# One transformer layer on one core: attention steps written out, maxima by halves, and routing spread through them

## The chip, the core and the metric

The kernel runs on one core of a Trainium2 chip. The core has a matrix engine (PE), a vector engine (DVE), a scalar engine for activations (ACT), a general engine (POOL), a sequencer that issues transfers (SP), 16 DMA engines, and two on-chip memories: SBUF with 128 partitions, and PSUM, into which PE writes. Every engine runs its own stream of instructions in order; semaphores tie the streams together. The metric is the device time of one execution, in microseconds (us).

## What is computed

x is 2 x 1024 tokens of 128 numbers. The layer is attention with 16 heads of 8 numbers each, followed by a mixture of 8 experts, each with its residual. Cut to what matters:

```python
x = x + attention(layernorm(x))
x = x + ffn(layernorm(x))

# attention: q, k, v = x@Wq+bq, ...; q and k rotated by position
bias = rel_bias_table[bucket]                 # by distance, 32 buckets, 128 and more are one
att  = (einsum('bhid,bhjd->bhij', q, k) + bias) / sqrt(8)
att  = softmax(where(causal, att, -inf))
y    = einsum('bhij,bhjd->bhid', att, v) @ Wp + bp

# ffn: softmax over 8 router logits, top 2 experts, each with 512 places
pos  = place of the token in its expert, in token order; keep = pos < 512
buf[e, pos] = x                               # scatter
out_e = (gelu(rms(buf)@Wg[e]) * (rms(buf)@Wu[e])) @ Wd[e] + buf
y    = x + sum over the 2 of w * out_e[pos] * keep
fallback for tokens that were not kept: gelu(fh@fWg) * (fh@fWu) @ fWd + x, fh = rms(x)
```

## The kernel before

**Tiles.** The 2048 tokens are 16 tiles of 128, in four chunks of 512 (CW); batch 0 is chunks 0 and 1. The 32 pairs of batch and head form eight groups (NG) of four heads (HG); groups 0 to 3 belong to batch 0.

**Projection.** For each chunk, PE turns the normalised x (turn_xn, L794), multiplies by Wq and Wk and their permuted copies (L803, L804) and by Wv (L811). DVE applies the rotation (L1137, L1139, L1145). ACT (L654, L659) and POOL (L564, L567) split each float32 product into three bf16 parts. SP stores the parts in DRAM (store_parts, L412) and loads them back, group by group, as stacks of 72 rows (load_stack, L446 to L454): 9 rows of 8 make the products of parts, row 72 on (M_ROW) take the negated row maxima, and the remaining rows up to 128 must be zero. POOL clears both stacks with memsets at the start.

**Two kinds of score.** For each group, S units (s_unit, L827 and L831; 23 a group) compute scores with the query on the partitions, only to find each row's maximum: DVE reduces them from two PSUM slots (L1182). Then unit M turns the maxima, DVE splits them into two bf16 rows (max_rows), and SP puts these into q_stack (L480). Now ST (L899; 12 units of four heads a group) forms the transposed scores with the maximum already subtracted, ACT takes the exponential (L689), POOL masks the diagonal and multiplies by the exponentials of the near biases (L590, L594), and AV (L923) multiplies by the values, with a column of ones that gives the sum. Y turns the result and DVE divides (L1199, L1205).

**Order.** Step s does the S units of group s and the ST and AV of group s-1; AV follows its ST by three units. plan() writes the order of a step by hand: S_AT says before which item each S unit stands, M_AT where M stands. Step 0 has scores alone, with eight FLIP units that turn the bias tables f_all (L931, L704) for POOL. Steps 2 to 7 are a loop of two turns of three steps. In the last step stand no S units; there the routing of batch 0 stands among the ST (TOKENS_AT): A turns the attention's output, B applies Wp and adds x, then layer norm, C and D give the router's logits, X is the exponential, E counts places. After the last AV comes the routing of batch 1 (TOKENS_LAST) with the fallback matmuls F and G. POOL sends each tile's rows to its two experts by indirect transfers (dispatch, L609), 32 in all, span by span (SPANS: two spans of eight tiles). Then come the experts and the sum over them.

**Buffers and queues.** Stacks, copies of the bias tables (b_grp, f_grp) and of the values (v_grp) stand in three buffers. SP issues, in order: x and weights, b_all and f_all, the rows of ones, store_parts(0) and (1), load_stack(0), store_parts(2) and (3), load_stack(1), and then for each step the next stack, f_grp and the maxima. PE's two PSUM slots are taken in turn by S, M, Y, A, B, C, D, E (slot_full, slot_used), and three PSUM banks (ps_st) by ST.

Of the kernel before, what the change touches and what calls it, by code (L numbers as in the profile page):

```python
# [28 lines left out]
VW = 32  # L29
E_NUM, FF, F4, CAP = 8, 256, 64, 512  # L30
STACK_IN = 10 * 16
PART_OUT = 4 * 16
# [23 lines left out]
Y_AT = (10, 4)  # L56
S_AT = [0, 0, 2, 3, 5, 7, 12, 13, 18, 21, 24, 25, 28, 30, 32, 34, 38, 40, 41, 44, 46, 48, 50]
M_AT = 58


# [16 lines left out]
def s_offset(t, k):  # L77
# [10 lines left out]
TOKENS_AT = {0: [("A", 0), ("A", 1)], 1: [("B", 0), ("B", 1)], 6: [("C", 0), ("C", 1)], 7: [("D", 0)],  # L88
             9: [("A", 2), ("X", 0), ("E", 0)], 10: [("NEAR", 10)], 11: [("NEAR", 11), ("B", 2)]}

LAST_NEAR = [10, 11]
N_FLIP = H * 2 * P // 512

TOKENS_LAST = [("A", 3), ("B", 3), ("F", 0), ("F", 1), ("C", 2), ("C", 3), ("D", 1), ("X", 1), ("E", 1),
               ("F", 2), ("F", 3), ("G", 0), ("G", 1), ("G", 2), ("G", 3)]


def exp_plan(last):


    out = []
    for u in range(NU):
        back = -1 if u < AV_LAG else 0
        tile = (u - AV_LAG) % NU
        items = [("ST", u, g) for g in range(HG)]
        av = [("AV", tile, back)]
        if tile == NU - 1 or tile == CH - 1:
            av.append(("EVAC", 1 if tile == NU - 1 else 0, back))
        items[AV_AT[u]:AV_AT[u]] = av
        if u == Y_AT[1]:  # L110
            items.append(("Y", 1, -1))
        if u == Y_AT[0] - 2 * last:
            items.append(("Y", 0, 0))
        out += items
    return out


def plan(prev, do_s, do_t, last):

    out = []  # L120
    for n, item in enumerate(exp_plan(last) + [None]):
        if do_s:
            out += [("S", su) for su in range(len(SUNITS)) if S_AT[su] == n]
            if n == M_AT:
                out.append(("M",))
        if n % 6 == 5 and n // 6 < N_FLIP and not do_t:
            out.append(("FLIP", n // 6))
        if item and do_t and (prev or item[0] == "ST" or item[-1] == 0):
            out.append(item)
        if last and item and item[0] == "ST" and item[2] == HG - 1:  # L130
            out += TOKENS_AT.get(item[1], [])
    if last:
        out += [("AV", t, 0) for t in range(NU - AV_LAG, NU)] + [("EVAC", 1, 0), ("Y", 1, 0)]
# [1411 lines left out]
```

## Time and profile before

| | us |
|---|---|
| median of three runs | 483.75 (483.43 to 488.08) |
| profiled execution | 482.86 |
| its span on the core | 481.1 |
| PE busy | 389.4 (81%) |
| DVE busy | 320.0 (67%) |
| POOL busy | 275.4 (57%) |
| ACT busy | 211.9 (44%) |

The span is what the profile covers, from the first to the last instruction; the profiled execution's own time is 1.76 us longer. Busy shares are means over stages with different limits. So the profile is read by stages: a table of stages gives each engine's busy time in a stretch, the granted clock of PE (1.00 is the higher of its two levels, 2.4 GHz), the busy share of the 16 DMA engines and what they moved. The chain of waits follows the work that ended last back from the end. A group of instructions is one line of the kernel on one engine, with its count, busy time, mean and the idle time ahead of it. Matmuls overlap in PE, so the busy times of its groups add up to more than the time that passed.

### The profile page before, as it was taken

The page shows a single profiled execution, that of the slowest core. Times are in us where ns is not written, and L with a number is a line of the kernel's source. Part 1 is how long each engine was busy: PE and PEld are TensorE (multiplying, and loading weights), DVE is VectorE, ACT ScalarE, POOL GpSimd, SP SyncE. Part 2 cuts the span into 40 slices and gives each one's busy share as a digit, 9 for nine tenths or more (in the row PEclk, how much of TensorE's full clock was granted, in tenths as well). Part 3 has the DMA queues.
Part 4 walks back from the last instruction along what each step waited for, and adds up shares of the span by engine and source line. Part 5 has one row for each costly group of instructions (what it writes and reads, how often), then busy time and mean ns, then how long its engine had stood idle before and what let it go on. Part 6 is the DMA issues. An engine that isn't in the chain of part 4 may idle for free.

```text
span 481.1 us, 8283 instructions
## 1 busy us (share of the span) xinstructions
PE 389.4 (81%) x2440; PEld 187.0 (39%) x2440; DVE 320.0 (67%) x702; ACT 211.9 (44%) x471; POOL 275.4 (57%) x229
## 2 busy tenths in 40 slices
PE   3398397799999999979999999877773677989820
PEld 0154143344444444424444444334333332655520
DVE  3989389676886877837868788495754714565514
ACT  1024212476776767736767676672420200322200
POOL 6637800287857868647578586683473470265650
PEclk9679789899999999999999999997976695999965
DMA  8186981720815947026026000160010012222118
GB/s 235 26 268 131 191 173 33 178 59 2 134 36 184 246 95 134 35 56 119 2 54 114 3 1 1 62 203 2 11 52 28 29 44 72 52 74 76 44 44 262
DMA packets 32561, 42.90 MB, mean 89 GB/s; under 512 B 6044, under 2 KB 26396, under 8 KB 31148
## 3 DMA queue, kind: packets, MB, share of 16 engines
q1 hardware_dynamic: 29334, 35.62, 31.7%
q0 software_dynamic: 2048, 4.11, 2.5%
q10 hardware_dynamic: 1136, 2.65, 1.6%
q8 instruction: 22, 0.36, 0.3%
q14 instruction: 21, 0.16, 0.1%
HBM read 27.61 MB, written 12.75 MB: 84 GB/s over the span
## 4 chain that ended last, share of the span: by engine, by line
PE 63%; DVE 16%; DMA 6%; issue 5%; another core or an unknown queue 4%; ACT 2%; POOL 2%; SPq 1%; ACTq 0%; DVEq 0%; POOLq 0%
PE ps_av L923 14%; PE ps_st L899 13%; PE ps_slot L827 13%; PE ps_slot L831 5%; PE ps_slot L1028 3%; PE ps_st L1018 2%; DVE neg_max L1182 2%; DMA b_grp<-b_all 2%; PE ps_st L1020 1%; PE ps_slot L1010 1%; PE ps_slot L942 1%; DMA bcol<-in_L_attn_bk_dram 1%; PE ps_slot L866 1%; PE ps_st L931 1%
## 5 line engine op out<-in xcount | busy, mean ns | idle before, releaser
L1182 DVE TENSOR_REDUCE neg_max<-ps_slot 128x1 f32<-128x640 f32 (+7 forms) x184 | 175.8, 989 | 47.5 <-PE ps_slot L831 46.3
L689 ACT ACTIVATE probs<-ps_st 128x512 f32<-128x512 f32 (+3 forms) x384 | 164.6, 495 | 88.5 <-PE ps_st L899 85.8
L594 POOL TENSOR_TENSOR probs<-probs,f_grp 128x960 f32<-128x960 f32 (+2 forms) x70 | 133.9, 1917 | 5.3
L827 PE MATMUL ps_slot<-k_stack,q_stack 128*128 128x512 bf16 (+3 forms) x384 | 102.8, 335 | 9.7 <-issue 3.5
L899 PE MATMUL ps_st<-q_stack,k_stack 128*128 128x512 bf16 (+3 forms) x384 | 100.4, 333 | 4.6 <-DMA q_stack<-max_rows 3.0
L590 POOL TENSOR_SCALAR_AFFINE_SELECT probs<-probs 128x512 f32<-128x512 f32 x63 | 40.0, 634 | 103.9 <-ACT probs L689 103.9
L923 PE MATMUL ps_av<-probs,v_grp 128*32 128x512 f32 (+3 forms) x768 | 82.6, 504 | 0.7 <-POOL probs L594 0.4
L831 PE MATMUL ps_slot<-b_grp,flip_b 128*128 128x240 bf16 (+2 forms) x288 | 67.4, 258 | 0.0
L899 PEld LDWEIGHTS ps_st<-q_stack,k_stack 128*128 128x128 bf16 x384 | 34.9, 98 | 66.5 <-ACT probs L689 46.0
L827 PEld LDWEIGHTS ps_slot<-k_stack,q_stack 128*128 128x128 bf16 x384 | 36.1, 100 | 47.4 <-DVE neg_max L1182 14.7
L618 POOL DMA_INDIRECT parts<-probs,e_tok x32 | 31.5, 984 | 37.4 <-DVE probs L1434 30.0
L609 POOL DMA_INDIRECT slots<-f_all,slot_no x32 | 31.8, 994 | 24.4 <-issue 12.2
L831 PEld LDWEIGHTS ps_slot<-b_grp,flip_b 128*128 128x128 bf16 x288 | 29.2, 101 | 16.5 <-issue 2.1
L772 PE MATMUL ps_av<-wide,ones_b 128*128 128x512 bf16 x48 | 19.0, 499 | 16.9 <-issue 8.4
L923 PEld LDWEIGHTS ps_av<-probs,v_grp 128*32 128x32 f32 x768 | 15.4, 108 | 25.2 <-issue 21.7
L737 ACT ACTIVATE probs<-ps_slot 128x512 f32<-128x512 f32 x8 | 4.8, 596 | 36.7 <-PE ps_slot L1010 33.3
L1018 PE MATMUL ps_st<-probs 128*128 128x512 f32 x32 | 17.8, 640 | 3.3 <-ACT probs L737 2.6
L1028 PEld LDWEIGHTS ps_slot<-k_stack,probs 128*128 128x128 f32 x128 | 16.7, 208 | 7.0 <-DVE probs L1423 3.8
L1028 PE MATMUL ps_slot<-k_stack,probs 128*128 (+1 forms) x128 | 17.6, 296 | 2.2 <-DVE probs L1423 2.0
L564 POOL TENSOR_TENSOR probs<-probs 128x512 f32<-128x512 f32 x8 | 9.5, 1191 | 16.6 <-ACT probs L654 16.6
L743 ACT ACTIVATE y_raw<-ps_st 128x512 f32<-128x512 f32 x16 | 9.5, 596 | 21.2 <-PE ps_st L1020 14.2
L772 PEld LDWEIGHTS ps_av<-wide,ones_b 128*128 128x128 bf16 x48 | 4.7, 100 | 29.5 <-issue 28.5
(156 smaller groups left out, 394.9 us busy)
## 6 DMA issues: line engine op xcount, KB each, us to landing
q_stack<-q_parts SPq DMA_DIRECT2D x24, 192.0 KB
f_grp<-f_all SPq DMA_DIRECT2D x6, 512.0 KB, 10.7
slots<-in_c_rows_dram SPq DMA_DIRECT2D x4, 528.0 KB, 6.1
probs<-slots SPq DMA_DIRECT2D x8, 264.0 KB
f_all<-g_vec SPq DMA_DIRECT2D x1, 2048.0 KB, 11.3
k_stack<-k_parts SPq DMA_DIRECT2D x16, 128.0 KB
b_grp<-b_all SPq DMA_DIRECT2D x8, 256.0 KB
parts<-in_c_rows_dram SPq DMA_DIRECT2D x4, 512.0 KB, 9.8
```

The costliest lines, as they stand in the source:

```text
L590: pool.affine_select(out=diag, in_=diag, compare_op=ALU.is_ge, fill=0.0, base=0, pattern=[[0, HG], [1, P]], channel_multiplier=-1).then_in ...
L594: pool.tensor_tensor(pr, pr, f_grp[:, fbuf, :, fo:fo + hi - lo], ALU.mult).then_inc(near_done, 1)
L609: pool.indirect_dma_start(slots[:, :], bass.IndirectOffsetOnAxis(ap=slot_no[:, k, t:t + 1], axis=0), u_rows[:, t, :], None, bounds_check=E ...
L618: pool.indirect_dma_start(parts[:, :], bass.IndirectOffsetOnAxis(ap=e_tok[:, i, j:j + 1], axis=0), e_out[i][:, j, :], None, bounds_check=2 ...
L689: act.activation(probs[:, u % PBUF, g, c0:512], ps_st[:, n % 3, c0:512], ACT.Exp, scale=SCALE).then_inc(exp_done, 1)
L827: pe.matmul(ps_slot[:, slot, o + lo:o + hi], q_stack[:, buf, g, t * P:(t + 1) * P], k_stack[:, buf, g, lo:hi], start=True, stop=(nlo >= nhi))
L831: mm = pe.matmul(ps_slot[:, slot, o + nlo:o + nhi], flip_b[:, :], b_grp[:, buf, g, f0:f0 + nhi - nlo], start=False, stop=True)
L899: pe.matmul(ps_st[:, n % 3, c0:512], k_stack[:, tbuf, g, kt * P:(kt + 1) * P], q_stack[:, tbuf, g, qb * 512 + c0:qb * 512 + 512], start=Tr ...
L923: mm = pe.matmul(ps_av[32 * g:32 * g + VW, c0:512], v_grp[:, vb, kt, g, :], probs[:, u % PBUF, g, c0:512], start=(u in (0, 4)), stop=(u in ...
L1018: pe.matmul(ps_st[:, c, :], wgu[i][:, c * P:(c + 1) * P], slotT[i], start=True, stop=True)
L1028: mm = pe.matmul(ps_slot[:, 1, i * 512 + j * C:i * 512 + (j + 1) * C], gated[i][:, c, j * P:(j + 1) * P], wd_all[:, bass.ds(2 * e + c, 1), ...
L1182: dve.tensor_reduce(neg_max[:, heads[0]:heads[-1] + 1, t], src, AX.X, ALU.max, negate=True).then_inc(slot_used, 1)
```

## The change

Everything in the attention is written out; one list, PLAN, gives the order for all engines, from the first projection to the last dispatch.

- **No loop, tables of places.** The places of S and M units are tables over all groups (S_BEFORE, M_BEFORE: the number of the ST item before which each stands); PSUM slots and banks are numbered from the list (SLOT_NO, ST_NO). The first 13 S units of group 0 stand ahead of any ST, the other ten among group 0's first 13 items, and S of group 1 begins at item 13.
- **Maxima in halves.** neg_max, max_rows and the stacks have halves of 512 tokens. M stands twice a group, one unit after S units 6 and 22, and SP puts each half's maxima in. ST waits for them at its units (0,0) and (1,0).
- **Start.** Layer norm runs on tiles 0 to 7, and tiles 8 to 15 later; ACT normalises chunks 1 to 3 and casts the constants. Only batch 0 is projected ahead of the steps. Each chunk's part of group 0 is stored first and loaded by halves.
- **Second batch in the steps.** Chunks 2 and 3 are projected beside units 13 to 16 and 18 to 21 (group 1), with the rotation's addition on POOL; six of eight FLIPs stand in group 0. SP stores them after the maxima of groups 1 and 2.
- **Zero rows.** The memsets are gone. ACT's queue loads zero rows from a constant (clear_rows): buffer 0 at the start, buffers 1 and 2 after MID(1,1), behind the other twelve heads of f_all and b_all. SP and PE wait for zero_in.
- **Copies.** f_grp, b_grp and v_grp are gone; f_all, b_all and v_all are used in place. AV's weights have 9 columns instead of 32.
- **Routing.** Batch 0's routing is cut into pieces at units 45 to 71 (groups 3 to 5), and eight of its dispatches stand at units 73 to 84. There are three spans of 8, 4 and 4 tiles: the second is routed in the last units and among the last AV, the third after. The fallback F and G stand after all routing. A and C turn into ps_st and ACT evacuates them. In the last group four near products instead of two are DVE's.

```diff
-SPANS = [(0, TPB), (TPB, TT)]
+SPANS = [(0, TPB), (TPB, TPB + CH), (TPB + CH, TT)]
-LAST_NEAR = [10, 11]
+LAST_NEAR = [7, 9, 10, 11]
...
+S_BEFORE = [
+    [0, 0, 0, 0, 0, 0, 0, 0, 0, 0, 0, 0, 0, 2, 3, 4, 4, 7, 8, 8, 11, 12, 13],
+    [13, 16, 16, 16, 16, 16, 18, 20, 23, 24, 24, 27, 28, 28, 31, 32, 34, 36, 38, 41, 43, 47, 50],
...
+M_BEFORE = [(0, 16), (21, 54), (69, 102), (119, 150), (167, 198), (214, 248), (264, 296), (311, 342)]
...
+def batch_two(c, unit):
+    return [(unit, 1, ("PROJ", c, 0)), (unit, 3, ("ADD", c, 0)), (unit + 1, 1, ("HI", c, 0), ("REST", c, 0)),
+            (unit + 1, 3, ("PROJ", c, 1)), (unit + 2, 0, ("MID", c, 0), ("ADD", c, 1)), (unit + 2, 2, ("HI", c, 1)),
+            (unit + 2, 3, ("LO", c, 0), ("REST", c, 1)), (unit + 3, 1, ("MID", c, 1), ("VP", c)),
+            (unit + 3, 3, ("LO", c, 1))]
...
+    *batch_two(2, 13), *batch_two(3, 18),
+    (45, 1, ("A", 0)), (46, 3, ("B", 0)), (47, 1, ("BN", 0, 0)), (47, 3, ("BN", 0, 1)),
...
+LAST = [("DISP", j // 2, j % 2) for j in range(len(DISPATCH_AT), 2 * TPB)] \
+    + [("C", 2), ("AV", NG - 1, NU - 3), ("RI", 1), ("D", 1), ("AV", NG - 1, NU - 2)] + choose(1) \
+    + [("AV", NG - 1, NU - 1), ("EVAC", NG - 1, 1), ("Y", NG - 1, 1), ("PR", 1)] + place(1) \
+    + [("A", 3), ("B", 3), ("BN", 3, 0), ("BN", 3, 1), ("RS", 2, 0), ("RS", 2, 1), ("RS", 2, 2), ("RS", 2, 3)] \
+    + [("U", t) for t in range(TT - CH, TT)] + [("RI", 2), ("C", 3), ("D", 2)] + choose(2) + [("PR", 2)] + place(2)
...
+        def clear_rows(eng, first, n, done):
+            for st, row in ((q_stack, M_ROW), (k_stack, M_ROW + 3)):
+                eng.dma_start(st[row:P, first:first + n, :, :, :].rearrange("p a h b c -> p (a h b c)").bitcast(F32),
+                              bass.AP(tensor=c_ones.tensor, offset=3 * NBUF * HG * T // 2,
+                                      ap=[[0, P - row], [1, n * HG * T // 2]])).then_inc(done, 16)
...
+            store_parts(0, (0,), first_out)
+            sp.wait_ge(first_out, FIRST_OUT)
+            load_products(0, 0, (0,), half_in[0])
+            store_parts(1, (0,), first_out)
+            sp.wait_ge(first_out, 2 * FIRST_OUT)
+            load_products(0, 0, (1,), half_in[1])
+            store_parts(0, (1, 2, 3), parts_out[0])
+            store_parts(1, (1, 2, 3), parts_out[1])
+            put_max(0, 0)
+            for c in range(2):
+                sp.wait_ge(parts_out[c], REST_OUT)
+            sp.wait_ge(zero_in[1], 32)
+            load_stack(1)
+            put_max(0, 1)
+            load_stack(2)
...
-            pool.memset(flat[0], 0.0).then_inc(zeroed, 1)
-            pool.memset(flat[1], 0.0).then_inc(zeroed, 1)
-            pool.memset(v_grp[:, :, :, :, :], 0.0).then_inc(zeroed, 1)
...
+                    if what == ("MID", 1, 1):
+                        act.wait_ge(vec_out, 32)
+                        load_tiles(act, f_all, g_vec, HG, H - HG, factors_rest)
+                        load_tiles(act, b_all, r_vec, HG, H - HG, toep_rest)
+                        clear_rows(act, 1, 2, zero_in[1])
...
+                    elif su == 0:
+                        pe.wait_ge(stack_in[n % NBUF], STACK_IN * fill_of(n))
+                        if n == 1:
+                            pe.wait_ge(zero_in[1], 32)
+                            pe.wait_ge(toep_rest, 16)
```

## Rows read from the trace of the kernel before

**Rows 1.** the span by stages, every engine (columns in the first line)

```profile
core 0: us, PE busy (x) PEld busy (x) DVE busy (x) ACT busy (x) POOL busy (x), PEclk, DMA share, GB/s
...
21.90:45.40 23.50, 20.51 (x68) 11.19 (x69) 20.76 (x57) 7.61 (x13) 11.36 (x9) 0.83 0.72 193
...
59.40:88.50 29.10, 22.92 (x113) 10.61 (x113) 23.55 (x27) 5.19 (x9) 0.80 (x1) 0.91 0.49 121
143.71:174.25 30.54, 30.54 (x242) 13.80 (x245) 23.59 (x30) 21.66 (x52) 21.95 (x17) 1.00 0.76 203
204.81:240.66 35.85, 32.33 (x241) 14.30 (x245) 23.59 (x30) 21.64 (x52) 21.97 (x17) 0.95 0.33 59
308.10:347.30 39.20, 32.28 (x236) 15.45 (x236) 27.34 (x109) 21.22 (x51) 21.84 (x17) 0.91 0.26 83
347.30:398.30 51.00, 31.51 (x132) 16.79 (x128) 22.81 (x117) 7.07 (x9) 29.91 (x31) 0.73 0.11 38
```

**Rows 2.** pieces of the chain of waits, in order of time: start, length

```profile
50.78 8.58 DMA b_grp<-b_all
64.22 0.87 PE ps_st L931 x2
...
86.63 1.88 DMA q_stack<-max_rows
```

**Rows 3.** DVE's time line at the start: start, length, what ran

```profile
13.03 7.77 DVE L1108 TENSOR_SCALAR probs<-x_sb,mv,rstd 128x128 f32<-128x128 f32 x8
```

**Rows 4.** SP's time line, the issues around the first stores

```profile
24.17 1.25 SPq L387 DMA_DIRECT2D f_all<-g_vec  x1
25.47 3.78 SPq L431 DMA_DIRECT2D k_stack<-in_c_ones_dram  x1
35.79 1.77 SPq L412 DMA_DIRECT2D q_parts<-probs  x4
```

**Rows 5.** groups of one step, 113.17 to 143.71: busy us, mean ns, idle before

```profile
L1182 DVE TENSOR_REDUCE neg_max<-ps_slot 128x1 f32<-128x1024 f32 (+7 forms) x24 | 23.3, 1000 | 5.0 <-PE ps_slot L831 4.9
...
L594 POOL TENSOR_TENSOR probs<-probs,f_grp 128x960 f32<-128x960 f32 (+2 forms) x9 | 17.0, 1895 | 0.7
L899 PE MATMUL ps_st<-q_stack,k_stack 128*128 128x512 bf16 (+3 forms) x49 | 12.6, 327 | 0.0
L827 PE MATMUL ps_slot<-k_stack,q_stack 128*128 128x512 bf16 (+3 forms) x48 | 12.4, 327 | 0.0
L923 PE MATMUL ps_av<-probs,v_grp 128*32 128x512 f32 (+3 forms) x100 | 10.9, 503 | 0.0
L831 PE MATMUL ps_slot<-b_grp,flip_b 128*128 128x240 bf16 (+2 forms) x36 | 8.1, 250 | 0.0
```

**Rows 6.** groups of the projection, 21.9 to 45.4

```profile
L803 PE MATMUL ps_slot<-probs,w_attn 128*128 128x512 f32 x14 | 9.4, 757 | 3.0 <-ACT probs L643 3.0
L804 PE MATMUL ps_slot<-probs,w_attn 128*128 128x512 f32 x14 | 8.5, 693 | 0.0
...
L1108 DVE TENSOR_SCALAR probs<-x_sb,mv,rstd 128x128 f32<-128x128 f32 x8 | 2.2, 337 | 0.0
```

**Rows 7.** transfers of the first 60 us: GB/s in 40 slices, one landing

```profile
GB/s 0 110 225 279 230 308 414 311 132 50 5 0 0 0 0 25 85 307 300 336 367 349 371 31 111 207 203 4 64 206 206 49 191 153 120 182 217 163 189 294
...
q_parts<-probs SPq DMA_DIRECT2D x16, 96.0 KB, 2.8
```

**Rows 8.** the page: GB/s in 40 slices of the span

```profile
GB/s 235 26 268 131 191 173 33 178 59 2 134 36 184 246 95 134 35 56 119 2 54 114 3 1 1 62 203 2 11 52 28 29 44 72 52 74 76 44 44 262
```

**Rows 9.** one group of the last step, 301.74 to 347.3

```profile
L1252 DVE TENSOR_SCALAR newton<-mv 128x8 f32<-128x8 f32 x1 | 2.2, 2209 | 0.0
```

**Rows 10.** one group of the tail, 347.3 to 398.3

```profile
L866 PE MATMUL ps_slot<-router,wide 128*128 128x8 f32 x16 | 3.6, 360 | 2.2 <-DVE wide L1234 2.2
```

**Rows 11.** POOL's time line: first and last of the second sixteen dispatches

```profile
377.74 0.98 POOL L609 DMA_INDIRECT slots<-f_all,slot_no  x1 [12.21 <-DVEq L1339]
...
397.29 0.98 POOL L609 DMA_INDIRECT slots<-f_all,slot_no  x1 [0.30 <-issue]
```

More of the change, by code:

```diff
@@ L118, in plan @@
[L118 to L133, printed above, removed]
-    return out
+FALLBACK = [("F", 0), ("F", 1), ("F", 2), ("F", 3), ("G", 0), ("G", 1), ("G", 2), ("G", 3)]
@@ new lines, in score_items @@
+def score_items():
+    out, late = [], []
+    for n in range(NG):
+        for su in range(len(SUNITS)):
+            out.append((S_BEFORE[n][su], ("S", n, su)))
+            late = [(left - 1, m) for left, m in late]
+            if su in M_AT:
+                late.append((M_LATE, ("M", n, M_AT.index(su))))
+            while late and late[0][0] <= 0:
+                m = late.pop(0)[1]
+                out.append((M_BEFORE[m[1]][m[2]], m))
+    return out + [(M_BEFORE[m[1]][m[2]], m) for _, m in late]
@@ new lines, in attention_plan @@
+def attention_plan():
+    out = list(PROLOGUE)
+    scores = score_items()
+    for i, items in enumerate(transposed_items()):
+        while scores and scores[0][0] <= i:
+            out.append(scores.pop(0)[1])
+        out += items
+    return out + LAST
+PLAN = attention_plan()
+ST_NO = {item: i for i, item in enumerate(x for x in PLAN if x[0] in ("ST", "FLIP", "XT", "A", "C"))}
+SLOT_NO = {item: i for i, item in enumerate(x for x in PLAN if x[0] in ("PROJ", "VP", "S", "M", "Y", "B", "D", "E"))}
@@ L483, in _, with stack_rows @@
[L483 to L492 removed]
+            load_tiles(sp, b_all, r_vec, 0, HG, toep_in)
+            load_tiles(sp, f_all, g_vec, 0, HG, factors_in)
+            def stack_rows(stack, buf, row, n, halves):
+                return stack[row:row + n, buf, halves[0]:halves[-1] + 1, :, :].rearrange("p h g t -> p h (g t)")
@@ new lines, in _, with normalise @@
+            act.activation(below_b[:, :], below, ACT.Copy).then_inc(const_b, 1)
+            def normalise(c):
+                for t in range(c * CH, (c + 1) * CH):
+                    act.wait_ge(bias_done, NORM_UNIT[c])
+                    if c >= 2:
+                        act.wait_ge(scores, ST_NO["XT", c - 2] + 1)
+                    act.activation(xn[c % 2][:, t % CH, :], x_sb[:, t, :], ACT.Identity, bias=xn_bias[:, t:t + 1],
+                                   scale=rstd[:, 0, t:t + 1]).then_inc(xn_done, 1)
@@ L976, in _ @@
+            for what in FALLBACK:
                 kind, c = what
@@ new lines, in pieces_of, with find_max @@
+            def pieces_of(b, piece):
+                first, end = SPANS[b]
+                return range(first, end) if end - first <= CH else range(first + piece * CH, first + piece * CH + CH)
+            def find_max(b, piece, k):
+                arr8 = views(b)[2]
+                if piece == 0:
+                    dve.wait_ge(slot_used, k + 1)
+                for t in pieces_of(b, piece):
+                    ins = dve.max(mx8[:, t, :], arr8(LG)[:, t - SPANS[b][0], :])
+                after(ins)
```

1223 lines of the change are left out of this document (637 added, 586 removed), and 14 rows, old and new, of tables (EXTRAS, S_BEFORE).

## The prediction, made before the changed kernel ran

> **What bounds the kernel now.** I read first the table of stages [rows 1]. It shows four kinds of stretch. From 143.71 us on, a step takes 30.54 us and PE is busy for all of it at full clock, beside 23.59 of DVE, 21.66 of ACT and 21.95 of POOL: PE bounds the steps, and nothing taken from another engine shortens them. Ahead of the steps stands a long start: the four chunks are projected, the first stack is awaited until 59.4 [rows 2], and then one step does only scores, 29.10 us with DVE busy for 23.55. The stretch from 204.81 is a step that holds the turn of the loop: 35.85 us, 5.3 more than its neighbours. The last step (308.1 to 347.3) is 39.2 us although it forms no scores, and from 347.3 to 398.3 PE is busy 31.51 of 51.0 us at a clock of 0.73.
>
> The chain of waits then names what ends these stretches [rows 2]: 8.58 us for the transfer of b_grp, which stands last among the loads of the first stack, and 1.88 us for the maxima to come round through max_rows. The time lines of DVE and SP show why the first stack is late: normalising eight tiles takes DVE 7.77 us [rows 3] beside POOL's memsets, and SP's first store starts at 35.79 [rows 4]. The groups of a step give the shares of PE [rows 5]. The two score lines are busy 12.4 + 8.1 = 20.5 of the four lines' 44.0 us. Matmuls overlap, so I scale: 20.5/44.0 of 30.54 is 14.2 us; without Y and M I take 13.7 us for S and 16.8 us for ST, AV and Y together.
>
> **The change, part by part.** The sum is made against the profiled execution's 482.86 us (span 481.1, 1.76 around it); the median of the runs is 483.75.
>
> *Start.* The first turn of x comes at 21.9 now, because all eight tiles are normalised first. With four tiles and no memset beside DVE, 13.03 + 4 x 0.34 = 14.4; the 0.34 is L1108's mean once the memsets are over [rows 6]. From that turn to the first store are 13.9 us (21.9 to 35.79 [rows 4]), so the first store at about 28.3, k's store some 3.3 later, 2.8 to land [rows 7], eight loads at some 0.36 of issue, and 2.8 again: the first half of group 0 stands at about 40 instead of 59.4. The second half follows one chunk (some 6.5 us) later, at 45 to 46, while DVE reduces the seven units of the first half. Sixteen units of the second half at 1.0 us each [rows 5] then end near 62: the scores of group 0 remain bound by DVE. So S of group 1 can start at 62.5 instead of 88.5, which is **-26.0**. Thirteen of the 48 ST of group 0 are done by then, which before began at 88.5: 13/48 x 16.8 = **-4.6**.
>
> *Second batch, beside group 1's ST (units 13 to 21).* Four PROJ, each two records of L803 and two of L804: 2 x 0.757 + 2 x 0.693 = 2.9 us at a clock of 0.83 [rows 1, 6], 2.4 at full clock, less some overlap: 8 to 11.6, I take 8. With eight V matmuls a pair of chunks and two turns of x some 3 more: **+11**. All of it is on PE, so it counts in full. POOL gets two additions and four differences a chunk at some 1.2 us beside its 21.95: about 36, under PE's 30.5 + 11. I cost this at nothing while PE covers it; as the additions bunch in nine units, without that cover it is 1 to 3 us.
>
> *FLIPs* 2 to 7 move from the score step, where DVE hid them, into the steps: 6 x 0.87 [rows 2] = **+5.2**. *The loop's turn* goes: **-5.3** [rows 1]. *Maxima in halves*: a second M in each step, one transposition and its wait of 0.3 us, eight times: **+2.4**; the row of maxima is sent earlier, and in the steps it was covered before.
>
> *Copies* of b, f and v: ACT loses 0.4 us and SP two issues a step, none of which ended a wait in a step. Nothing, while ACT has 9 us of slack a step. The 9-column weights of AV instead of 32 stream the same columns: nothing.
>
> *Routing of batch 0 in pieces.* It leaves the last step. That has no scores and should then run near its ACT floor of 21.7 or PE's 16.8, plus the two near products and A2, B2: 24 instead of 39.2, **-15.2**. What stretched it shows at L1252 [rows 9]: a DVE operation on 128x8 elements took 2.21 us, about a near product of POOL (mean 1.90 [rows 5]). PE's share of the routing is now paid beside groups 3 to 5, where PE is the bound. The last step's 32.28 of PE less 16.8 is 15.5, the bound from above, and holds A2, B2 and cold stretches too; nothing is the one from below; I take half, **+7.7**. DVE has 7 us of slack a step, enough for pieces that run alone, but at 2.2 each for only three: the rest of that risk goes to the range (up to +8).
>
> *Tail.* After the last AV the routing of the second span takes until 377.74, and 16 dispatches at 1.28 us end at 398.3 [rows 11]. The third span has four tiles: 8 dispatches fewer, -10.3; half of the router's 3.6 us [rows 10], -1.8, and as much again for half of the normalising and searching; place(1) and PR(1) stand ahead of A3, some twelve short operations, +2: **-11.9**. The experts (398.3 to 481.1) are unchanged.
>
> The sum: -26.0 - 4.6 + 11 + 5.2 - 5.3 + 2.4 - 15.2 + 7.7 - 11.9 = -36.7, so 446.2 us if no new wait appears.
>
> *Zero rows by DMA.* One does, I expect. Before, POOL cleared the stacks. Now ACT's queue carries, behind MID(1,1), the rest of f and b (2304 KB), 56 rows of q_stack (896 KB) and 53 rows of k_stack (848 KB, 16 KB a row). SP waits for zero_in[1] ahead of load_stack(1) and put_max(0,1); behind that wait stand the second half of group 0's maxima, so PE's ST(0,4), and S(1,0). MID(1,1) comes at about 36.5 (half 1's store). Nothing before shows such a transfer. From below: 262 GB/s over all engines, as in the page's last slice [rows 8], is 4048 KB in 15.5 us, at 52, no wait. From above: if k_stack's rows go through one engine, 848 KB plus its sixteenth of the 3200 KB ahead (200 KB). One engine's pace is between 262/16 = 16.4 GB/s (64 us, landing at 100) and a sixteenth of the fastest slice, 414/16 = 25.9 [rows 7] (40.5 us, at 77). The nearest row is L431, few long rows from the same constant into the same tile: 72 KB held SP 3.78 us [rows 4], 19 GB/s, far nearer to one engine than to all; but it stood behind 2048 KB of f_all, so I take the 25.9. Then nine issues (3.3) and 1.9 to land [rows 2]: PE goes on at 82 instead of 62.5: **+19.5**, and the forecast is **466**.
>
> Of such a transfer's spread the Trainium skill, "DMA: Bandwidth & Descriptors", section "Why a DMA increments its semaphore by 16 and not by 1", says that a DMA uses the largest number of engines up to 16 that divides the slowest dimension of both sides. By that 56 rows take 14 engines and 53, a prime, one; by it the sum is 466, by an even spread 446. No run here shows it yet.
>
> **The rivals.**
>
> *The clears are hidden.* If the rows are spread like other transfers (for it: all slices of DMA at work reach 200 to 400 GB/s [rows 7]; against: L431), zero_in[1] is there at 52, and the time is 446, with 436 to 455 for the sizes of projection, routing and POOL. Chance 0.30.
>
> *One engine at a busy slice's mean pace: slower than before.* At 16.4 GB/s the landing is at 100, PE goes on at 105.6, a wait of 43 us, and the time is 489. It decides from a landing at 95, that is below 17.9 GB/s. For it: the same engine must carry its part of all stores and loads meanwhile. Against: 25.9 in the fastest slice. Chance 0.10. Paces between 18 and 22 give 470 to 482, about as before: 0.08 for the part within 1%.
>
> *ACT is held by issuing.* L431 held its queue 3.78 us for three rows; were it 1.26 us for each of 109 rows, ACT, which evacuates everything PE turns, would stand still. Even 20 us of it would undo the gain left at 466. Against: the issue of all 2048 KB of f_all held SP 1.25 [rows 4]. Chance 0.04.
>
> *Pieces of routing meet POOL.* DVE's some 80 small operations in groups 3 to 5 take 2.2 us, as L1252 did [rows 9], whenever they meet a product; DVE becomes the bound of those steps: up to +8 on any of the cases above. Chance 0.06 as what decides (470 to 473).
>
> **The numbers.** Forecast 466 with 0.42 (its own range 456 to 474); hidden clears 0.30; a slower engine 0.18; ACT held 0.04; routing 0.06. One per cent is about what a measurement of this kernel can tell from no change. Faster by more than that: 0.42 + 0.30 + 0.06 + 0.02 = 0.80; within it 0.07; slower 0.10 + 0.03 = 0.13. The range leaves out the slow engine's case and the best of the hidden case: 438 to 482.
>
> **What would show it.** On PE's waits: one long wait at S(1,0) or ST(0,4) whose releaser is a DMA, 77 to 82 us in; without it the clears were hidden. The first score matmul near 40. The stretch of group 1 about 41 us, those of groups 3 to 5 about 33, PE busy throughout; a wait for DVE neg_max there would mean the routing's pieces. The last step 24 us with no 2-us operations of DVE. Dispatches: the last eight alone behind the routing, ending some 38 us after the last AV. It is wrong if group 0 is later than 50, if POOL ends the waits of AV in group 1, or if the last step stays above 30.

## The result, and the profile after

| | before | after |
|---|---|---|
| median of runs, us | 484.40 (482.28 to 488.08) | 528.77 (527.52 to 529.97) |
| ratio, with its interval | | 1.0907 (1.0876 to 1.0938) |
| span of the profiled execution, us | 481.1 | 527.2 |

The change makes the kernel 44 us slower; the forecast was 466, on the other side. Where some runs of a kernel were in a slower state, medians and ranges here are of the others. Four views show where the time goes. First the table of stages of the changed kernel: at 37.30 SP issues the first store, at 67.60 the first score matmul runs, at 94.30 the first one of group 0's second half, and from 151.21 on each boundary is the moment at which a group's last output leaves ps_av.

```profile
core 0: us, PE busy (x) PEld busy (x) DVE busy (x) ACT busy (x) POOL busy (x), PEclk, DMA share, GB/s
...
37.30:67.60 30.30, 5.34 (x13) 2.10 (x13) 1.40 (x7) 4.26 (x10) 4.49 (x1) 0.61 0.65 176
67.60:94.30 26.70, 6.21 (x32) 3.17 (x32) 6.26 (x7) 0.00 (x0) 0.00 (x0) 0.63 0.31 86
94.30:151.21 56.91, 53.44 (x332) 23.13 (x333) 42.12 (x52) 29.88 (x67) 25.02 (x20) 0.93 0.27 45
151.21:197.61 46.40, 41.57 (x275) 17.85 (x274) 30.88 (x48) 25.84 (x59) 35.85 (x30) 1.00 0.30 62
197.61:229.46 31.85, 31.09 (x240) 13.24 (x239) 23.73 (x32) 21.81 (x51) 21.96 (x19) 1.00 0.23 39
...
262.86:303.07 40.21, 34.16 (x256) 14.70 (x255) 36.30 (x63) 23.67 (x55) 24.86 (x19) 1.00 0.17 31
303.07:341.67 38.60, 33.95 (x260) 14.75 (x258) 33.03 (x81) 21.93 (x53) 19.52 (x16) 1.00 0.19 33
...
374.28:404.35 30.07, 24.06 (x166) 9.12 (x165) 12.05 (x55) 18.50 (x46) 20.61 (x18) 0.92 0.41 126
404.35:527.20 122.85, 80.35 (x360) 46.74 (x360) 61.91 (x260) 19.45 (x33) 47.03 (x48) 0.81 0.22 68
```

From 37.3 to 94.3 PE is busy 11.55 of 57 us, and every other engine less. Groups 4 and 5 (from 262.86) take 8.4 and 6.8 us more than group 2 (from 197.61), with DVE busy for most of them. Cut in the same way, the kernel before ends group 0 at 124.87, its groups 1 to 7 take 223.8 and the rest 132.5. The difference of 46.1 us between the spans is thus +26.3 up to the end of group 0, +29.4 in groups 1 to 7 (253.1) and -9.6 in the tail (122.85).

The chain of waits of the changed kernel names what ends the long start (start, length):

```profile
6.30 20.65 SPq L516
...
37.83 8.28 DMA k_parts<-part_all
49.52 27.09 DMA k_parts<-part_all
79.21 15.07 DMA k_stack<-k_parts
...
154.01 1.27 POOL token_rows L662
156.02 1.16 POOL token_rows L668
157.84 2.22 POOL probs L695
160.06 1.24 POOL token_rows L662
```

SP's time line has the same from the side of the issuing queue (start, length, what):

```profile
6.30 20.65 SPq L516 DMA_DIRECT2D router<-in_L_ffn_Wr_dram  x1
...
37.28 0.50 SPq L512 DMA_DIRECT2D q_parts<-part_all  x1
37.83 0.49 SPq L512 DMA_DIRECT2D k_parts<-part_all  x1
...
49.52 0.42 SPq L512 DMA_DIRECT2D k_parts<-part_all  x1
76.63 0.31 SPq L549 DMA_DIRECT2D q_stack<-q_parts  x1
...
83.86 7.56 SPq L512 DMA_DIRECT2D k_parts<-part_all  x3
```

The router is 4 KB, and SP is held 20.65 us in issuing it; the issue begins 0.7 us after ACT's queue had issued the first clear of k_stack (424 KB, 53 rows). So the first store leaves at 37.28, where 35.79 stood before [rows 4] and 28.3 was forecast. Half 1's store of k then lands after 27.09 us, where a store took 2.8 [rows 7], and a load of 64 KB behind it after 15.07. The transfers of 0 to 115 us show what runs meanwhile (40 slices of 2.9 us):

```profile
GB/s 48 255 255 393 159 99 24 27 24 31 38 72 1 191 370 362 327 171 198 142 28 26 26 25 30 24 41 172 225 131 36 82 52 22 135 108 121 58 0 0
```

Twice, from 17 to 29 us and from 57 to 75, the whole core moves 24 to 31 GB/s: the pace of one engine that the prediction took from the fastest slice (25.9). The table of stages, cut out of the second of these stretches, gives the share of the DMA engines, which is that of one in sixteen (0.0625):

```profile
58.00:74.00 16.00, 5.81 (x31) 3.16 (x32) 4.34 (x6) 0.00 (x0) 0.00 (x0) 0.57 0.06 27
```

### The profile page after: what moved, and what is told of

It reads as the page before. It is cut to its first block, busy times and chain, and to the rows that moved or that the text cites. A ratio compares the mean times of both kernels' runs of the same rounds, so it can differ in the third digit from the quotient of the medians.

```text
span 527.2 us, 7341 instructions
## 1 busy us (share of the span) xinstructions
PE 393.6 (75%) x2461; PEld 180.7 (34%) x2461; DVE 320.8 (61%) x764; ACT 219.4 (42%) x485; POOL 261.7 (50%) x226
## 4 chain that ended last, share of the span: by engine, by line
PE 47%; DVE 15%; DMA 12%; SPq 7%; POOL 7%; issue 6%; ACT 3%; another core or an unknown queue 2%; DVEq 0%; POOLq 0%; ACTq 0%
PE ps_av L1043 10%; PE ps_slot L934 9%; PE ps_st L1014 8%; DVE neg_max L1261 7%; DMA k_parts<-part_all 7%; SPq L516 4%; PE ps_slot L938 3%; POOL probs L695 3%; DMA k_stack<-k_parts 3%; PE ps_av L879 2%; PE ps_st L1116 2%; ACT probs L824 2%; PE ps_slot L1126 2%; PE ps_slot L1108 1%
## 5 line engine op out<-in xcount | busy, mean ns | idle before, releaser
L824 ACT ACTIVATE probs<-ps_st 128x512 f32<-128x512 f32 (+3 forms) x384 | 167.8, 494 | 146.2 <-PE ps_st L1014 140.4
L695 POOL TENSOR_TENSOR probs<-probs,f_all 128x960 f32<-128x960 f32 (+2 forms) x68 | 129.4, 1902 | 10.7 <-ACT probs L824 5.6
L1014 PE MATMUL ps_st<-q_stack,k_stack 128*128 128x512 bf16 (+3 forms) x384 | 103.4, 330 | 5.3 <-ACT probs L824 4.6
L692 POOL TENSOR_SCALAR_AFFINE_SELECT probs<-probs 128x512 f32<-128x512 f32 x61 | 38.8, 636 | 123.8 <-ACT probs L824 123.5
L1043 PE MATMUL ps_av<-probs,v_all 128*9 128x512 f32 (+3 forms) x768 | 81.1, 496 | 2.0 <-POOL probs L695 1.6
L938 PE MATMUL ps_slot<-b_all,flip_b 128*128 128x240 bf16 (+2 forms) x288 | 67.3, 258 | 0.0
L728 POOL DMA_INDIRECT parts<-probs,e_tok x32 | 31.4, 981 | 44.8 <-DVE probs L1587 36.5
L700 POOL DMA_INDIRECT slots<-token_rows,slot_no x32 | 32.4, 1012 | 27.1 <-DVEq L1461 19.1
L938 PEld LDWEIGHTS ps_slot<-b_all,flip_b 128*128 128x128 bf16 x288 | 29.0, 101 | 14.7 <-issue 1.8
L879 PE MATMUL ps_av<-wide,ones_b 128*128 128x512 bf16 x48 | 16.5, 425 | 8.3 <-ACT below_b L753 8.2
L1022 PE MATMUL ps_st<-f_all,wide 128*128 128x512 f32 x16 | 9.9, 717 | 15.9 <-DMA f_all<-g_vec 15.6
L1043 PEld LDWEIGHTS ps_av<-probs,v_all 128*9 128x9 f32 x768 | 11.6, 89 | 25.3 <-issue 17.6
L1126 PE MATMUL ps_slot<-k_stack,probs 128*128 (+1 forms) x128 | 17.3, 292 | 3.7 <-DVE probs L1576 3.7
L850 ACT ACTIVATE y_raw<-ps_st 128x512 f32<-128x512 f32 x16 | 9.5, 596 | 20.7 <-PE ps_st L1118 11.7
L668 POOL TENSOR_TENSOR token_rows<-token_rows,part_all 128x512 f32<-128x512 f32 x8 | 9.2, 1156 | 16.4 <-ACT part_all L776 16.4
```

Source lines behind the costliest of these rows:

```text
L692: pool.affine_select(out=diag, in_=diag, compare_op=ALU.is_ge, fill=0.0, base=0, pattern=[[0, HG], [1, P]], channel_multiplier=-1).then_in ...
L695: pool.tensor_tensor(pr, pr, f_of[:, n % (H // HG), :, fo:fo + hi - lo], ALU.mult).then_inc(near_done, 1)
L700: pool.indirect_dma_start(slots[:, :], bass.IndirectOffsetOnAxis(ap=slot_no[:, k, t:t + 1], axis=0), u_rows[:, t, :], None, bounds_check=E ...
L728: pool.indirect_dma_start(parts[:, :], bass.IndirectOffsetOnAxis(ap=e_tok[:, i, j:j + 1], axis=0), e_out[i][:, j, :], None, bounds_check=2 ...
L824: act.activation(probs[:, u % PBUF, g, c0:512], ps_st[:, ST_NO[what] % 3, c0:512], ACT.Exp, scale=SCALE).then_inc(exp_done, 1)
L938: mm = pe.matmul(ps_slot[:, slot, o + nlo:o + nhi], flip_b[:, :], b_of[:, n % (H // HG), g, f0:f0 + nhi - nlo], start=False, stop=True)
```

## The experiments

They ran on four chips, on which the kernel before took 485.0 to 489.4 us; so ratios, and lengths within a trace, are compared first. Five of the kernels ran several times and have an interval; the other seven ran once and are read by their traces. Four kernels take up the clears. The rival theories: it is the one engine; it is the bytes; it is something else at the start.

**Both clears on many engines.** The 53 rows of k_stack are loaded as 5 and 48.

```diff
+SPLIT = (1, 2)
...
-            for st, row in ((q_stack, M_ROW), (k_stack, M_ROW + 3)):
...
+            pieces = [(q_stack, M_ROW, P), (k_stack, M_ROW + 3, P)]
+            if n in SPLIT:
+                pieces = [(q_stack, M_ROW, P), (k_stack, M_ROW + 3, M_ROW + 8), (k_stack, M_ROW + 8, P)]
+            for st, row, end in pieces:
```

> Both zero loads of k_stack's 53 rows are issued as 5 + 48 rows, with the same bytes. Theory 'one engine': the late start comes only from the 53-row transfers, which hold one DMA engine and everything that has a share on it. Then the router's issue (20.65 us in the changed kernel) is under 1 us, the first score matmul comes at about 42 instead of 67.65, no wait of 15 us or more for k_stack<-k_parts remains, S of group 1 begins at about 65 instead of 113, and the time is 478 to 484. Rival 'bytes': the zero rows are long and many, and 2.6 MB more traffic at the start delays the stores whatever way it is spread: the first scores stay after 60 and the time above 515. The steps themselves (46.4, 31.9, 33.4, 40.2, 38.6, 32.6, 30.1 us from group 1 on) should stay as they are under both.

498.34 us (495.45 to 499.34), ratio 1.017 (1.0102 to 1.0238): the span is 30.6 us shorter, but 478 to 484 was expected. Two other signs missed as well: the issue of the router still holds SP for 7.39 us, where under 1 was expected, and S of group 1 begins at 80.15, not at 65. The PE time line of this kernel has two waits (in brackets the idle time before, and its releaser):

```profile
41.51 0.29 PE L938 MATMUL ps_slot<-k_stack,q_stack 128*128 128x128 bf16 x1 [7.17 <-DMA k_stack<-k_parts]
...
62.65 0.61 PE L938 MATMUL ps_slot<-k_stack,q_stack 128*128 128x512 bf16 x1 [14.58 <-DMA k_stack<-k_parts]
```

The first half is there at 41.5 (forecast: 40). The second half still comes late, and now because of the bytes, as this kernel's table of stages shows:

```profile
core 0: us, PE busy (x) PEld busy (x) DVE busy (x) ACT busy (x) POOL busy (x), PEclk, DMA share, GB/s
...
41.50:62.65 21.15, 5.99 (x32) 3.11 (x33) 6.26 (x7) 4.15 (x10) 4.49 (x1) 0.66 0.99 209
```

All 16 DMA engines are busy for 0.99 of the stretch, where the changed kernel had 0.65 and 0.31 at 176 and 86 GB/s.

**Only the first clear split, only the second.** The same edit, with SPLIT = (1,) (n = 1, buffer 0) or (2,) (n = 2, buffers 1 and 2).

> Only the zero load of buffer 0 (424 KB, at the start) is issued as 5 + 48 rows; that of buffers 1 and 2 stays at 53 rows. By 'one engine' the first store moves from 37.3 to about 28, and the second zero load, issued at about 35, still delays the second half of group 0 and the stacks by some 30 us: time about 517. By 'bytes' no change: 528.

> Only the zero load of buffers 1 and 2 is issued as 5 + 48 rows; that of buffer 0 stays at 53 rows. By 'one engine' the router's issue still holds SP for some 20 us and the first store stays at 37, but the second half of group 0 lands at about 52 instead of 94, S of group 1 begins at about 72, and the time is about 488. By 'bytes' 528.

Split first: 518.62, span 517.0, as expected (517); split second: 507.34, span 505.7. Group 0 ends at 140.67 and 128.88, against 151.21 with neither and 118.52 with both: 10.5 and 22.3 us for one alone and 32.7 for both. So each clear costs its own share, nearly independent of the other, with the same bytes in all four kernels. With the first alone split, PE's time line shows almost the wait that was forecast:

```profile
41.02 0.29 PE L938 MATMUL ps_slot<-k_stack,q_stack 128*128 128x128 bf16 x1 [6.46 <-DMA k_stack<-k_parts]
...
63.00 0.61 PE L938 MATMUL ps_slot<-k_stack,q_stack 128*128 128x512 bf16 x1 [15.06 <-DMA k_stack<-k_parts]
...
88.90 1.04 PE L1018 MATMUL ps_st<-q_stack,k_stack 128*128 128x512 bf16 x2 [19.18 <-DMA q_stack<-max_rows]
```

A wait of 19.18 us at the first ST (forecast 19.5), until 88.9 instead of 82. But what it waits for is not zero_in[1]: it is the first half's maxima, so that the two lengths agree is chance. On SP's time line of the same kernel their issue is over at 72.8, and the next issue, behind the wait for zero_in[1], comes at 88.57, with the end of the long transfer:

```profile
52.19 13.46 SPq L516 DMA_DIRECT2D k_parts<-part_all  x3
65.70 7.12 SPq L573 DMA_DIRECT2D q_stack<-max_rows  x2
88.57 0.32 SPq L553 DMA_DIRECT2D q_stack<-q_parts  x1
```

The expectation for the second split alone, 488, was 19 too low: it took no account of the bytes.

**No zero loads at all.** POOL clears the rows with memsets, as before, and SP and PE wait for those.

```diff
-                eng.dma_start(st[row:P, first:first + n, :, :, :]...)
+            for st in (q_stack, k_stack):
+                eng.memset(st[0:P, first:first + n, :, :, :]..., 0.0).then_inc(done, 1)
```

> The zero rows are written by POOL's memsets again (buffer 0 first of all, buffers 1 and 2 after the weights are rearranged); no zero rows are loaded. Theory 'bytes, too': with the spread of e1_both the start still carried 2.6 MB of zero rows, and its second half of group 0 waited 14.58 us for k_stack<-k_parts while the DMA engines were 0.99 busy (41.5 to 62.65). Without these bytes that wait is under 6 us, the second half of group 0 starts at about 50, and the kernel is 10 to 15 us faster than e1_both. Rival 'the f and b tables': the 2304 KB of f_all and b_all behind the same point are enough to fill the engines, and the gain over e1_both is under 4 us. Second rival: POOL's memsets beside DVE's layer norm cost what they save, and the first scores come after 45 instead of 41.5.

485.31 us (483.28 to 487.49), ratio 1.0003 (0.9966 to 1.0039). On PE the long waits are gone:

```profile
41.21 0.29 PE L935 MATMUL ps_slot<-k_stack,q_stack 128*128 128x128 bf16 x1 [8.04 <-DMA k_stack<-k_parts]
...
49.83 0.61 PE L935 MATMUL ps_slot<-k_stack,q_stack 128*128 128x512 bf16 x1 [1.70 <-DMA k_stack<-k_parts]
```

The zero loads are the whole loss: 43.8 us by the spans, 30.6 for the one engine (527.2 to 496.6) and 13.2 for the bytes (496.6 to 483.4); by the end of group 0 within the traces it is 32.7 and 12.7. What is left of the change is worth nothing net, though its start saves 19.0 (group 0 ends at 105.83). The next runs ask where that goes; all but the first build on this kernel.

**Light products in groups 4 and 5** (from the kernel with both clears split). POOL's product with the near bias is one column wide there; the rest of it is left out.

```diff
+                if n in (4, 5):
+                    hi = lo + 1
+                    pr = probs[:, u % PBUF, :, lo:hi]
```

> As e1_both, and in groups 4 and 5 POOL multiplies one column instead of the near products (their bias factors are left out, so these two groups' output is not the layer's). Theory 'products lengthen DVE's pieces': in groups 4 and 5 no DVE operation on 128x8 or 128x128 elements takes over 0.5 us, and the two groups take 33 to 35 us each instead of 40.2 and 38.6, so 8 to 12 us less than e1_both. Rival 'too many pieces': DVE's own work and its waits between dependent pieces fill the steps: both stay within 2 us of what they were.

489.64 us, span 488.0 against 496.6 on the same chip. Groups 4 and 5 take 34.01 and 34.29 us instead of 40.2 and 38.6, 10.5 less. The DVE groups of the changed kernel in group 4, and below them those of this kernel (count, busy us, mean ns, idle before), tell why:

```profile
L1261 DVE TENSOR_REDUCE neg_max<-ps_slot 128x1 f32<-128x640 f32 (+7 forms) x23 | 22.2, 989 | 2.1 <-PE ps_slot L938 1.7 <-DVE max_rows L1271 0.2
L1343 DVE TENSOR_SCALAR token_rows<-x_sb,mv,rstd 128x128 f32<-128x128 f32 x8 | 5.2, 701 | 0.0
L1175 DVE SCALAR_TENSOR_TENSOR rstd<-newton,rstd 128x16 f32<-128x16 f32 x3 | 2.4, 816 | 0.1
L1333 DVE TENSOR_SCALAR newton<-mv 128x8 f32<-128x8 f32 x1 | 1.5, 1457 | 0.0
```

```profile
L1268 DVE TENSOR_REDUCE neg_max<-ps_slot 128x1 f32<-128x640 f32 (+7 forms) x23 | 22.2, 989 | 2.1 <-PE ps_slot L945 1.5 <-DVE max_rows L1278 0.3
L1350 DVE TENSOR_SCALAR token_rows<-x_sb,mv,rstd 128x128 f32<-128x128 f32 x8 | 2.3, 341 | 0.0
...
L1182 DVE SCALAR_TENSOR_TENSOR rstd<-newton,rstd 128x16 f32<-128x16 f32 x3 | 0.5, 175 | 0.1
```

The same operations take 701 and 816 ns beside POOL's wide products and 341 and 175 without; the reductions take 989 either way. In the two groups DVE is busy 36.30 and 33.03 us in the changed kernel and 30.01 and 28.52 in this one: 10.8 less, about the 10.5 by which the groups are shorter. Behind a stretched operation stands the next reduction, and PE waits for it, as the waits of the changed kernel in group 4 show (who waits for whom: us, times, longest):

```profile
PEld ps_slot L934 <- DVE neg_max L1261: 5.8, 9, 1.6
PE ps_slot L934 <- DVE neg_max L1261: 4.1, 5, 1.3
```

With light products the first of these is 1.2 us in group 4, and the second does not occur.

**Normalised rows on ACT.** The eight L1343 operations become ACT activations.

> As e5_memset, and the second layer norm's rows (U) are written by ACT instead of DVE. e4_light showed that DVE's pieces are stretched beside POOL's products. In the changed kernel the eight U took DVE 5.2 us in group 4, of 2.2 without the stretch. Theory: group 4 becomes 4 to 6 us shorter (40.2 to about 35), group 5 stays at 38.6, and the last routing gets about 1 us shorter. Rival: ACT then waits for DVE's row_bias in its own order and holds the exponentials: group 4 gains under 2 us.

486.40 in one run; groups 4 and 5 take 39.8 and 38.5, where 35 was expected for group 4. The rival holds: ACT now waits 2.7 us for DVE's bias of the rows (xn_bias), and the exponentials stand behind it.

**The rotation's addition on DVE.** It leaves POOL in group 1.

> As e5_memset, and the rotation's addition of chunks 2 and 3 is DVE's instead of POOL's. Theory: group 1 (46.4 us in the changed kernel, where PE's work alone is 41.5) is held by POOL, which does additions, differences and near products in turn (154 to 166 us); with four operations of 1.2 us fewer it takes 42 to 44. Rival: the additions are as late on DVE, stretched beside POOL, and group 1 stays within 1 us.

486.41 in one run; group 1 takes 46.7 against 46.4. No change, as the rival had it.

**All dispatches after the last product.** No dispatch of batch 0 stands in groups 6 and 7's units; all 16 follow the last near product.

```diff
-DISPATCH_AT = [73, 74, 76, 78, 79, 80, 82, 84]
+DISPATCH_AT = []
```

> As e5_memset, and all 16 dispatches of batch 0 stand after the last near product, none at units 73 to 84. Theory: in groups 6 and 7 POOL alternates dispatches and near products and ends waits of AV; without them group 6 goes from 32.6 to 30.6 and group 7 from 30.1 to 27 or less, while POOL has room after the last AV (it waits 12 us for the last span's rows there): 3 to 5 us faster in all. Rival: the 16 dispatches, 20.5 us, push the second and third span's dispatches back and the end stays within 1 us.

491.95 in one run, not faster: group 6 stays at 32.6 and the last group grows from 30.7 to 36.6. The dispatches run from 341.87 to 363.06, and in that time two waits of other engines end late. Four lines of this kernel's time line:

```profile
359.41 0.60 ACT L770 ACTIVATE wide<-ps_st 128x512 f32<-128x512 f32 x1 [2.38 <-remote]
...
360.16 1.84 PE L976 MATMUL ps_slot<-router,wide 128*128 128x8 f32 x8 [5.04 <-ACT wide L770]
...
362.08 0.98 POOL L703 DMA_INDIRECT slots<-token_rows,slot_no  x1 [0.30 <-issue]
...
365.21 0.19 DVE L1369 TENSOR_TENSOR token_rows<-ps_slot,token_rows 128x32 f32<-128x32 f32 x1 [7.18 <-remote]
```

ACT's L770 copies what PE had written by 354.5 and starts 2.4 us after ACT's own last operation; DVE's L1369 needs PE's L976, which ended at 362.0, and starts 3.2 us later, after the last dispatch. What delays them, the trace doesn't show ("remote").

**Batch 0's routing back in the last group.** A, B to POS of batch 0 move from units 45 to 70 to units 84 to 93, all 16 dispatches behind them.

> As e5_memset, and the routing of batch 0 stands in the last group again (units 84 to 93, the two chunks together), with its 16 dispatches behind the last near product. Theory: PE is the bound in groups 3 to 5 and not in the last, so the spread paid for the routing where it costs most. Groups 3, 4 and 5 then take 30.6 to 31 us each instead of 33.4, 40.2 and 38.6 (together -20), the last group grows from 30.7 to about 38, the tail by 3 to 6: net -5 to -10 against e5_memset. Rival: the last group cannot take it in, DVE's pieces in a row push the last AV by 15 us or more, and the kernel ends within 3 us of e5_memset or later.

489.30 us (487.07 to 492.32), ratio 1.0078 (1.0039 to 1.0118): slower than before by some 0.8%. Groups 3 to 5 take 31.85, 32.00 and 31.84, in sum 16.5 less; group 6 35.2 and the last 42.4 (2.6 and 11.7 more), the tail 128.9 (5.1 more). So both are right in part: the pieces cost near what the theory said (20), and the last group has no room for them. Spread out they are 3 us better by these stages.

**The last AV ahead of the second span's search,** and both edits together:

```diff
-    + [("C", 2), ("AV", NG - 1, NU - 3), ("RI", 1), ("D", 1), ("AV", NG - 1, NU - 2)] + choose(1) \
-    + [("AV", NG - 1, NU - 1), ("EVAC", NG - 1, 1), ("Y", NG - 1, 1), ("PR", 1)] + place(1) \
+    + [("AV", NG - 1, NU - 3), ("AV", NG - 1, NU - 2), ("AV", NG - 1, NU - 1), ("EVAC", NG - 1, 1), ("C", 2), \
+       ("Y", NG - 1, 1), ("RI", 1), ("D", 1)] + choose(1) + [("PR", 1)] + place(1) \
```

> As e5_memset, and in the list after the last unit the three last AV, EVAC and Y stand ahead of D and the choice of the second span instead of between them. Theory: the last AV waits in PE's order behind C, D of the second span and DVE's operations for them; set free, the last EVAC comes 3 to 5 us earlier, and the third span's routing, which sets the end, with it: 3 to 5 us faster than e5_memset. Rival: the second span's dispatches then come later and, POOL being in order, hold the third's: within 1 us.

> e9_back and e10_avfirst together. If both theories hold: 8 to 14 us under e5_memset, so 471 to 477 where the kernel before takes 485. If the last group is then bound by DVE's routing, the two do not add and it stays with e9_back.

Alone it gave 483.37 in one run: last group 26.1 instead of 30.7, tail 124.2 instead of 123.8. From the end of group 6 on that is 150.3 us, and 148.8 in the next kernel, which keeps this order; the eight kernels that leave this part as the change has it take 152.1 to 156.1. So the gain of 3 to 5 us that was expected is in the traces; in the whole time it is no larger than the runs' spread. With the routing in the last group it gave 492.18 (ratio 1.0161, 1.0083 to 1.0239), where 471 to 477 was expected if both theories held: the last group is 32.8 instead of 42.4, and the tail 138.5 instead of 128.9, so what left the group came back behind it.

**Tables loaded later.** From the kernel with the last AV moved alone: the other twelve heads of f_all and b_all are issued by SP behind group 0's second half.

```diff
+            load_tiles(sp, f_all, g_vec, HG, H - HG, factors_rest)
+            load_tiles(sp, b_all, r_vec, HG, H - HG, toep_rest)
```

> As e10_avfirst (memsets for the zero rows, the last AV ahead of the second span's routing), and the other twelve heads of f_all and b_all, 2304 KB, are issued by SP behind the loads of group 0's second half, not by ACT at about 34 us beside the loads of the first half. Theory: in e5_memset the first half's loads, issued at 32 to 34.9, landed only at 41.2, because these tables shared the engines; free of them they land at about 37, and the whole kernel ends 3 to 5 us earlier than e10_avfirst: 478 to 481 where the kernel before takes 484 to 485, ratio about 0.99. Rival: the loads are slow by themselves (eight transfers of 32 to 96 KB behind their stores), the first score stays at 40 to 41, and the time at 483; or the tables now come late for FLIP 2 and for S of group 1, which then wait for them.

485.25 us (480.01 to 486.99), ratio 1.000 (0.9956 to 1.0043). The first score comes at 37.89 instead of 40.18 in the kernel that this one is built on, and the gain is given back at the first ST, on PE's time line of this kernel:

```profile
37.89 0.29 PE L932 MATMUL ps_slot<-k_stack,q_stack 128*128 128x128 bf16 x1 [4.64 <-DMA k_stack<-k_parts]
...
56.09 1.03 PE L1012 MATMUL ps_st<-q_stack,k_stack 128*128 128x512 bf16 x2 [5.37 <-DMA q_stack<-max_rows]
```

SP's next issue behind the tables (the other heads' parts) is held 5.68 us, and the maxima stand behind it. No version tried here beats the kernel before by more than its interval.

## Why the prediction was wrong, step by step

**The clears (forecast +19.5; measured +43.8).** Right: the 53 rows go through one engine, and its pace is that of the fastest slice (24 to 31 GB/s against 25.9). By the rule of the Trainium skill, "DMA: Bandwidth & Descriptors", section "Why a DMA increments its semaphore by 16 and not by 1", 53 rows take one engine and 48 take 16; the DMA share of 0.06 while the 53 rows run, and the 30.6 us that splitting them into 5 and 48 is worth, agree. The row that tipped the forecast towards one engine told nothing of it, though: L431's 3.78 us [rows 4] is the length of an issue, and the same 72 KB are issued in 0.51 us in the changed kernel (at 31.63). As far as it rested on that row, this part was right by luck. Wrong is the step "PE goes on at 82": it priced the transfer only at its own semaphore, zero_in[1]. Everything else that has a share on that engine stands behind it too, on another queue as well: half 1's store (27.09), a load (15.07), the issue of the router (20.65). And the first clear, 424 KB at 5.64 us, was in no term of the sum at all, though it is the same call with n = 1. Before the first ST all of this is on the path of PE, while zero_in[1] itself ended no wait of PE in the changed kernel. The bytes, 13.2 of the 43.8, were counted as 15.5 us beside other work; with the clears split, the second half's loads stood behind them (DMA share 0.99). The first score, at 67.6, is past the 50 that the prediction had named as the sign of its error. The landing, forecast at 77, is 88.57 at the latest in the kernel with the first clear split: ACT was held 7.86 us in issuing q_stack's rows, so k_stack's were issued at 41.37 instead of 36.5, and until 56 many other transfers ran beside them. In the changed kernel ACT was held 6.83 us there, with no wait of PE that ended on it.

**The start without the clears (forecast: group 0 ends at 99.8; measured 105.83 in the kernel with memsets).** The first store left at 28.61 (28.3), the first half was there at 41.21 (40), S of group 1 began at 67.47 (62.5), and from there to the end of group 0 it took 38.4 us, where 36.4 - 4.6 + 5.2 + 0.3 = 37.3 was the sum. The second half came at 49.83 instead of 45.5: its stores, issued at 34.92 and 35.96, took 6.5 us to land beside the tables, not the 2.8 of before [rows 7].

**The last step (forecast -15.2; measured -3.9).** Two errors. Its 39.2 us [rows 1] were cut at the start of the step; between the same two points of the code, the last outputs of two groups, the last step of before is 34.0 (314.63 to 348.63). And the 24 was a floor of ACT with two near products added: ACT is busy 18.5 of 30.07, and the rest is waits between DVE, POOL and PE for the search of the second span, which stood ahead of the last AV; with the search moved behind, the group is 26.1 and the tail as long as with it. The last group's 30.07 is also past the 30 that the prediction had named as a sign of its error.

**Routing in pieces (forecast +7.7; measured +20.5 in groups 3 to 5** by the kernel with memsets: 33.40 + 40.20 + 38.56 - 3 x 30.54). The rival "pieces meet POOL" named the mechanism, and gave it a chance of 0.06 as what decides. It was shown: light products take 10.5 us off, and without the pieces the three groups are 16.5 shorter (the kernel with the routing back). PE's own share was sized right: in groups 3 to 5 it is busy 32.57, 34.16 and 33.95, in sum 7.4 more than three times group 2's 31.09, where 7.7 was taken. What was put into the range and not into the sum is the stretching. L1252 had the sign already [rows 9]. The forecast weighed it against 7 us of DVE's slack in a step, but group 4 alone has 12.7 us of pieces (36.30 of DVE where a step had 23.59), and the reductions that stand behind each of them come late as well, and PE waits for those. The Trainium skill, "SBUF — State Buffer", section "Who interferes with whom", says that a DVE operation with two SBUF inputs contends with a GpSimd instruction that reads SBUF, that one in a mode with two ports contends with GpSimd, and that a tensor_reduce never does. L1175, which has two SBUF inputs (816 ns against 175), and the reductions (989 either way) agree; these reductions read PSUM, though, so they are a weak test, and whether L1343 (701 against 341) runs in such a mode no run shows.

**The projection (forecast +11; measured +15.9).** PE's part was right: 41.57 busy against 31.09 in group 2 is 10.5. The rest is 4.8 us of PE idle in group 1, where the chain of waits, shown above from 154.01 on, goes through POOL's additions and differences (L662, L668) and the products between them (L695); 1 to 3 had been named for that cover gone. Moving the additions to DVE gave nothing, so whether the additions, the differences or the products set the pace stays open.

**The smaller terms.** A second M: group 2 takes 31.85 for 30.55, +1.3 where 0.3 was forecast. The loop's turn is gone: group 3, before 35.86, is 33.40 with the first pieces of routing in it and 31.85 without.

**The tail (forecast -11.9; measured -9.6).** The number is near by luck: two misses cancel. The routing shrank more than forecast: from the end of group 7 to the end of the last dispatch it is 32.3 us for 49.6, 17.3 less. But "the experts are unchanged" failed. In the kernel before, their first matmul stood 4.9 us behind the last dispatch [rows 11]:

```profile
403.19 1.06 PE L1010 MATMUL ps_slot<-wide,probs 128*128 128x128 f32 x4
```

In the changed kernel it stands 13.5 us behind. Most of the fallback and the 32 matmuls whose result nothing reads (keep_warm, L879) ran beside the dispatches before; now PE does them between the last routing and the experts, and the chain of waits goes through them:

```profile
435.71 0.98 POOL L700 DMA_INDIRECT slots<-token_rows,slot_no  x1 [0.30 <-issue]
```

```profile
437.23 1.95 PE L1097 MATMUL ps_slot<-fw,y_turned 64*128 64x128 f32 x16
439.11 11.15 PE L879 MATMUL ps_av<-wide,ones_b 128*128 128x512 bf16 x32
450.22 0.63 PE L1108 MATMUL ps_slot<-wide,probs 128*128 128x128 f32 x4
```

Both kernels issue the experts' first load 1.2 us after the last dispatch, so these matmuls are the likely cause of the other 8.6 us; no run takes them away to show it.

Without the clears the misses are 6.0 at the start, 4.6 in group 1, 1.6 in groups 2 and 6, 11.9 in groups 3 to 5 (20.5 less the 7.7 and three times 0.3 for M), 11.6 in the last group (-3.3 in the kernel with memsets, where -15.2 and 0.3 were the sum) and 3.3 in the tail (-8.6 there): in sum 39.0. 446.2 + 39.0 is 485.2, and 485.31 was measured. Had the clears been hidden, as that rival has it, the time would thus have been 485 and not its 446: of the 63 us between forecast and measurement the clears are 24 and the rest of the sum 39. All these misses have one sign: in the main, gains were taken from the floor of one engine, and costs from work that runs alone.

## What to carry to other kernels

A transfer that falls on one DMA engine is not only late itself: price every transfer that has a share on that engine and is issued after it, on every queue, and choose row counts that split (48 and 5, not 53). A line of the time line on an issuing queue is the length of an issue, not of its transfer. Compare a stage before and after between the same two points of the code, and don't credit a stage with the floor of its busiest engine until the chain of small steps in it is followed. Small vector operations placed beside wide products of POOL cost what they take there, plus the reductions that stand behind them. Work that was hidden beside a stage comes onto the path when that stage shrinks or the work is moved behind it.

## What the runs showed of the hardware that was not expected

First, a queue was held in issuing a transfer of 4 KB for 20.65 us while another queue's long transfer occupied one engine; with that transfer split it was 7.39 us. Second, while POOL issued indirect transfers one behind the other (16 in 21 us), a wait of ACT ended 2.4 us and one of DVE 3.2 us after the work that they wait for and the engine's own last operation were over (above). That group was 6 us longer; the one run shows the coincidence, and neither the mechanism nor how much of the 6 us it is.
